# A graph network on one core: 200 edge tiles ranked during the counting, a sixth window sorted, no drain of TensorE between windows

## What was changed

Four things. The first 200 tiles of edges are ranked during the counting, in 50 rounds of four tiles with a matmul, a product, a sum and a one-hot on all four at once, and scattered there. Six windows are sorted, not five: 1570 tiles are ranked in all (1430 before), 1370 of them in the layers; since PSUM holds five windows' ranks at once, the sixth takes the place of the first after a pause of 16 turns. The edge stage then has 319 units (345 before) and 319 chunks (294 before). The drain at the end of a window is gone: ScalarE waits for the window's last matmul instead. In the last normalisation the squares go to ScalarE and the final product to GpSimd. Some small matmuls of the counting write to another PSUM bank and are read later.

```diff
-SORTED = 5
+SORTED = 6
+RANK_SLOTS = 5
+RANK_COLS = RANK_SLOTS * BLOCKS
...
+EARLY = 200
+ROUNDS = EARLY // STREAMS
...
+EARLY_LOT, ROUND_EVERY = 48, 5
+ROUND_LOT = {EARLY_LOT + ROUND_EVERY * r: r for r in range(ROUNDS + 1)}
...
-        for b in range(0, BLOCKS, step):
-            blocks = list(range(b, min(b + step, BLOCKS)))
+        b = 0
+        while b < BLOCKS:
+            n = min(step, BLOCKS - b)
+            if 0 < (BLOCKS - b - n) * tiles <= CHUNK_TILES // 2:
+                n -= 1
+            blocks = list(range(b, b + n))
...
+            def put_round(r):
...
+                pool.wait_ge(s_erow, r + 1)
+                for t in range(r * STREAMS, (r + 1) * STREAMS):
+                    g = t // GRAN
+                    pool.wait_ge(s_take[g % 2], TAKE0[g % 2] + 16 * (g // 2 + 1))
+                    G.indirect_dma_start(out=sorted_recs[:, :], out_offset=bass.IndirectOffsetOnAxis(ap=early_rows[:, t:t + 1].bitcast(I32), axis=0),
+                                         in_=early_taken[g % EARLY_BUFFERS][:, t % GRAN, :], in_offset=None).then_inc(s_put[g % PUTS], 16)
...
+            def early_rank(r):
...
+                    dve.wait_ge(s_eturn, r + 1)
+                    V.tensor_tensor(early_product, early_ps, early_hot[r % 2], ALU.mult).then_inc(s_eread, 1)
...
+                    link(V.tensor_reduce(rows, early_product.rearrange("p (s c) -> p s c", s=STREAMS), axis=AX.X, op=ALU.add))
+                    V.tensor_scalar(rows.bitcast(I32), rows, float(SORTED_ROWS - 1), 0.0, ALU.min, ALU.max).then_inc(s_erow, 1)
...
+            def early_round(r):
...
+                    pe.wait_ge(s_eread, r)
+                    for s in range(STREAMS):
+                        cells = slice(s * BLOCKS, (s + 1) * BLOCKS)
+                        last = M(early_ps[:, cells], early_after[:, s % 2, :], early_hot[(r - 1) % 2][:, cells], start=False, stop=True,
+                                 skip_group_check=True)
+                if r < ROUNDS:
+                    pe.wait_ge(s_ehot, r + 1)
+                    for s in range(STREAMS):
+                        cells = slice(s * BLOCKS, (s + 1) * BLOCKS)
+                        last = M(early_ps[:, cells], early_before[:, s % 2, :], early_hot[r % 2][:, cells], start=False, stop=True,
+                                 skip_group_check=True)
...
-                act.wait_ge(s_dwin, m + 1)
+                act.wait_ge(s_step, STEP0 + PIECE_MARK[m, PIECES - 1])
...
-                pe.drain().then_inc(s_dwin, 1)
```

More of the change, by code:

```diff
@@ L198 @@
 X_TURN = ROWS_TURN + 2
-X_AT = min(n for n, item in enumerate(ITEMS) if item.half == ORDER[X_TURN])
-X_STEP = 24
+X_CHUNK = -(-min(n for n, item in enumerate(ITEMS) if item.half == ORDER[X_TURN]) // P)
+X_AT = X_CHUNK * P + TURN_AT
+TOP_AT, POWER_AT = (c * P + TURN_AT + 40 for c in (X_CHUNK, X_CHUNK + 1))
 def halves_of(w):
@@ L270, with slot_of, tile_at, early_take_turn @@
 SORTED_ROWS = BUCKET_ROW[SORTED] + LATER_TILES * P
-FLAG_AFTER = (RANKED + STREAMS) // RANKS + 1
+EARLY = 200
+ROUNDS = EARLY // STREAMS
+EARLY_TAKES = EARLY // GRAN
+EARLY_BUFFERS = 4
+assert EARLY % (2 * GRAN) == 0 and EARLY <= FIRST_GRANULE[1] * GRAN
+RENEW_AT = END_GRANULE[1] * GRAN + 40
+FLUSH, REST_SLOTS = STREAMS, 8
+PAUSE = FLUSH + REST_SLOTS + STREAMS
+RENEWED = BLOCKS + 1
+RENEW_SLOT = RENEW_AT - EARLY
+assert END_GRANULE[1] * GRAN <= RENEW_AT <= FIRST_GRANULE[RANK_SLOTS] * GRAN
+SLOT_END = RANKED - EARLY + PAUSE
+FLAG_AFTER = (SLOT_END + STREAMS) // RANKS + 1
+def slot_of(t):
+    return t - EARLY + (PAUSE if t >= RENEW_AT else 0)
+def tile_at(slot):
+    if slot < RENEW_SLOT:
+        return slot + EARLY
+    return slot + EARLY - PAUSE if RENEW_SLOT + PAUSE <= slot < SLOT_END else None
+EARLY_LOT, ROUND_EVERY = 48, 5
+ROUND_LOT = {EARLY_LOT + ROUND_EVERY * r: r for r in range(ROUNDS + 1)}
+READ_LOT = {EARLY_LOT + ROUND_EVERY * r + LOT_BUFFERS: r for r in range(-1, ROUNDS)}
+READ_ITEM = [LOT_LIST[EARLY_LOT + ROUND_EVERY * r + LOT_BUFFERS].begin for r in range(ROUNDS)]
+PUT_CHUNK = [(n - TURN_AT) // P + STAGES + 2 for n in READ_ITEM]
+assert PUT_CHUNK[-1] < CHUNKS
+ITEMS_TO = [sum(ORDER.index(item.half) <= n for item in ITEMS) for n in range(HALVES)]
+def early_take_turn(g):
+    if g < EARLY_BUFFERS:
+        return 4
+    put = PUT_CHUNK[((g - EARLY_BUFFERS + 1) * GRAN - 1) // STREAMS]
+    return next(n for n in range(HALVES) if ITEMS_TO[n] >= (put - STAGES - 1) * P + TURN_AT + 3 * P // 2)
+EARLY_TAKE_TURN = [early_take_turn(g) for g in range(EARLY_TAKES)]
 LARGEST = 2.0 ** 14
@@ L278 @@
 KEYS_A = 1280
-FILLS, FILLS_A_TURN = -(-BUCKET_ROW[SORTED] * RECORD // P // KEYS_A), 6
+FILLS, FILLS_A_TURN = -(-BUCKET_ROW[SORTED] * RECORD // P // KEYS_A), 8
 TAKE_EVERY = 3.75
 def plan_marks():
-    pieces, ranks, nodes = {}, [], []
+    pieces, ranks, nodes, ends = {}, [], [], []
     marks, turns = 0, 0
@@ L302, in plan_marks, with rank_windows, rank_width, wraps @@
     nodes.append(marks + 1)
[L303 to L310, removed]
+    assert len(ranks) == RANKED - EARLY and len(ends) == 2
+    return pieces, ranks, nodes, ends
+def rank_windows(t):
+    return [w for w in windows_of(t // GRAN) if w <= SORTED]
+def rank_width(t):
+    return sum(1 if w == SORTED else BLOCKS for w in rank_windows(t))
+def wraps(t):
+    return RANK_SLOTS - 1 in rank_windows(t) and RANK_SLOTS in rank_windows(t)
+def rank_cells(row, t):
+    if wraps(t):
+        return row[:, 0:RANK_COLS].rearrange("p (s c) -> p s c", s=RANK_SLOTS)[:, 0:RANK_SLOTS:RANK_SLOTS - 1, :]
+    a = rank_windows(t)[0] % RANK_SLOTS * BLOCKS
+    return row[:, a:a + rank_width(t)]
+def hot_cells(row, t):
+    cells = row[:, 0:rank_width(t)]
+    return cells.rearrange("p (s c) -> p s c", s=2) if wraps(t) else cells
+assert all(len(rank_windows(t)) <= 2 and (not wraps(t) or SORTED not in rank_windows(t)) for t in range(RANKED))
+assert all(RANK_SLOTS not in rank_windows(t) for t in range(RENEW_AT)) and all(min(rank_windows(t)) > 1 for t in range(RENEW_AT, RANKED))
 Chunk = namedtuple("Chunk", "w row tiles blocks begins ends")
@@ L598, in gnn_kernel @@
         s_load = sem("s_load")
+        s_early = sem("s_early")
+        s_ehot = sem("s_ehot")
+        s_eturn = sem("s_eturn")
+        s_eread = sem("s_eread")
+        s_erow = sem("s_erow")
         s_w = sem("s_w")
@@ L838, in _ @@
             for n, half in enumerate(ORDER):
-                if n == 2:
+                if n == 0:
                     sp.wait_ge(s_zero, 2)
-                if n >= 2:
-                    for k in range((n - 2) * FILLS_A_TURN, min((n - 1) * FILLS_A_TURN, FILLS)):
-                        fill(k)
+                for k in range(n * FILLS_A_TURN, min((n + 1) * FILLS_A_TURN, FILLS)):
+                    fill(k)
+                for g in range(EARLY_TAKES):
+                    if EARLY_TAKE_TURN[g] == n:
+                        take_early(g)
                 done += sum(o.half == half for o in OCTETS)
@@ L868, in _ @@
             sp.wait_ge(s_outdeg, 1)
-            take_records(0)
-            take_records(1)
-            taken_now = 2
+            taken_now = EARLY_TAKES
+            for n in range(2):
+                take_records(taken_now)
+                taken_now += 1
             for m, (n, i, w) in enumerate(DENSE):
@@ L910, in sorted_edges @@
             def sorted_edges():
-                for s in range(2):
+                for s in range(PUTS):
                     sp.wait_ge(s_put[s], PUT_END[s])
-                sp.wait_ge(s_dwin, len(DENSE))
+                sp.wait_ge(s_step, STEP0 + PIECE_MARK[len(DENSE) - 1, PIECES - 1])
                 def load_attr(n):
@@ L1008, in _, with select_tables @@
             G.memset(d0_cells(len(ITEMS), SLOTS), 2.0 * NODES).then_inc(s_rows_d0, 1)
+            def select_tables(before_rows, after_rows):
+                for s, (before, after) in enumerate(((ALU.is_gt, ALU.is_ge), (ALU.is_ge, ALU.is_gt))):
+                    G.affine_select(out=before_rows[:, s, :], in_=before_rows[:, s, :], pattern=[[1, P]], compare_op=before,
+                                    fill=0.0, base=0, channel_multiplier=-1)
+                    G.affine_select(out=after_rows[:, s, :], in_=after_rows[:, s, :], pattern=[[-1, P]], compare_op=after,
+                                    fill=0.0, base=0, channel_multiplier=1)
             def near_rows(n):
@@ L1043, in _, with early_tables, item_edges_and_puts @@
             bases(base_check).then_inc(s_tri, 1)
+            def early_tables():
+                pool.wait_ge(s_search, len(SETS))
+                for s, sign in enumerate((1.0, -1.0)):
+                    G.memset(early_before[:, s, :], sign)
+                    G.memset(early_after[:, s, :], sign).then_inc(s_early, 1)
+                pool.wait_ge(s_early, 2)
+                select_tables(early_before, early_after)
+                for s in range(STREAMS):
+                    last = G.iota(early_base[:, s * BLOCKS:(s + 1) * BLOCKS], [[BUCKET_TILES[0] * P, BLOCKS]],
```

(86 more changed lines are left out.)

230 lines of the change are left out of this document (160 added, 70 removed).

## The computation

```python
# part 1: three graph convolutions
x0 = x
for W, b in layers:                       # 3 layers
    h = x * out_norm[:, None]
    agg = segment_sum(h[src], dst) * in_norm[:, None]
    x = elu(agg @ W + b)
x = layernorm(x0 + x)
# part 2: a convolution with edge attributes
msg = relu(x[src] + edge_attr @ W_edge.T + b_edge)
h = (x + segment_sum(msg, dst)) @ W1.T + b1
h = relu(batchnorm(h)) @ W2.T + b2
out = layernorm(x + h)
```

## The kernel as it stood

| | us |
|---|---|
| median of 3 runs (7573.07 to 7594.44) | 7583.28 |
| the profiled execution's own time | 7578.38 |
| its span | 7576.6 |
| TensorE busy in it (73%) | 5545.4 |
| VectorE busy (55%) | 4187.1 |
| GpSimd busy (51%) | 3847.8 |
| ScalarE busy (30%) | 2265.4 |

### Profiler output for the unedited kernel

How to read it: one execution, slowest core, us unless ns; L and a number is a source line. 1 busy time by engine, 2 the same in 40 slices (tenths; PEclk the granted TensorE clock), 3 DMA queues, 4 the chain that set the end, 5 groups by cost and what they waited for, 6 DMA issues and landing times. The chain is left out here.

```text
span 7576.6 us, 110208 instructions
## 1 busy us (share of the span) xinstructions
PE 5545.4 (73%) x39640; PEld 3189.3 (42%) x39684; DVE 4187.1 (55%) x13606; ACT 2265.4 (30%) x4057; POOL 3847.8 (51%) x3824
## 2 busy tenths in 40 slices
PE   5899999987777767777777764666666666666666
PEld 3466666764333333333333322333333333333334
DVE  5689877996333333333343113656666655555556
ACT  2788888851000000000001111223323322222222
POOL 6133333751544444445544555555555566655552
PEclk8999999998888888898888886888888887877777
DMA  3432434424555555556556641111111111111111
GB/s 103 172 122 113 149 141 141 139 90 138 181 175 185 179 157 180 180 186 197 168 178 198 209 164 28 33 31 32 32 33 33 33 31 32 32 31 31 31 32 32
DMA packets 438372, 825.00 MB, mean 109 GB/s; under 512 B 161667, under 2 KB 267153, under 8 KB 431121
## 3 DMA queue, kind: packets, MB, share of 16 engines
q1 hardware_dynamic: 305310, 710.67, 28.3%
q0 software_dynamic: 117952, 81.54, 5.7%
q10 hardware_dynamic: 14562, 25.66, 1.2%
HBM read 621.34 MB, written 196.13 MB: 108 GB/s over the span
## 5 line engine op out<-in xcount | busy, mean ns | idle before, releaser
L1113 POOL DMA_INDIRECT rows_f<-table,src_key x1725 | 1704.3, 988 | 1168.7 <-DVE rows_f L1713 680.9
L1078 POOL DMA_INDIRECT sorted_recs<-onehot,rows x1280 | 1232.1, 963 | 1347.1 <-DMA onehot<-edge_recs_dram 844.4
L2253 PE MATMUL banks<-wide,rows_f 128*128 128x512 fp8e4 (+1 forms) x4900 | 1286.6, 406 | 306.5 <-issue 304.4
L1936 ACT ACTIVATE wide<-banks 128x784 fp8e4<-128x784 f32 x1563 | 1206.5, 825 | 403.0 <-PE banks L2175 300.1
L1025 POOL DMA_INDIRECT onehot<-edge_runs_dram,rows_f x472 | 665.8, 1411 | 924.9 <-DVE onehot L1217 763.8
L2342 PE MATMUL banks<-w_edge_blk,rows 80*128 80x320 f32 x690 | 348.3, 595 | 820.9 <-DVE rows_f L1713 614.8
L1505 DVE SCALAR_TENSOR_TENSOR onehot<-banks,onehot 128x98 f16<-128x98 f32 (+2 forms) x1113 | 295.1, 265 | 1058.4 <-PE banks L2235 479.1
L1706 DVE TENSOR_SCALAR rows_f<-banks,iota_p 128x512 f16<-128x512 f32 x294 | 220.7, 751 | 1154.5 <-remote 751.8
L2140 PE MATMUL banks<-wide,onehot 128*128 128x392 fp8e4 x3125 | 787.6, 332 | 11.6 <-issue 11.4
L2253 PEld LDWEIGHTS banks<-wide,rows_f 128*128 128x128 f16 x4900 | 460.6, 104 | 776.3 <-issue 476.7
L2175 PE MATMUL banks<-rows_f 128*128 128x196 f16 (+2 forms) x5011 | 674.3, 257 | 139.5 <-ACT wide L1936 80.2
(11 more groups left out here) (350 smaller groups left out, 8232.2 us busy)
## 6 DMA issues: line engine op xcount, KB each, us to landing
wide<-counts SPq DMA_DIRECT2D x504, 896.0 KB
counts<-wide SPq DMA_DIRECT2D x49, 3136.0 KB
rows_f<-table,src_key POOLq DMA_INDIRECT x1725
sorted_recs<-onehot,rows POOLq DMA_INDIRECT x1280
sorted_recs<-rows SPq DMA_DIRECT2D x28, 640.0 KB
rows<-attr_dram SPq DMA_DIRECT2D x345, 40.0 KB
onehot<-edge_recs_dram SPq DMA_DIRECT2D x143, 90.0 KB
agg_a<-attr_dram ACTq DMA_DIRECT2D x50, 250.0 KB
```

The source lines that it names most:

```text
L1078: G.indirect_dma_start(out=sorted_recs[:, :], out_offset=bass.IndirectOffsetOnAxis(ap=keys_of(t, t + 1).bitcast(I32), axis=0), in_=taken[g ...
L1113: G.indirect_dma_start(out=g_rows[:, n % ROW_RING, k, :], out_offset=None, in_=table32[:, :], in_offset=bass.IndirectOffsetOnAxis(ap=src_k ...
L1936: A.activation(win_counts[o.half % 2][:, :, d0:d0 + o.quads * QUAD].rearrange("p b (q c) -> p b q c", c=QUAD), counted, ACT.Copy, scale=UN ...
L2253: last = M(acc_d[m % 2].rearrange("p (h d) -> p h d", h=2)[:, 0:h, :], layer_rows[n][:, block, :], pieces[:, PLACE[k], 0:h, c * HALF:(c + ...
```

## Forecast, written ahead of the run

It took TensorE as full in the counting and chunk steps, not GpSimd's gathers, as setting the edge stage. Counting +40, ranking -35, drains -75, edge stage +127, normalisation -5 gave +52 us: 7635 us, range 7470 to 7730.

## Measured

The edit saved 2.4% of the run time.

The change makes the kernel faster: 7400.8 us (median of 8 runs, 7383.8 to 7437.6) against 7586.8 us for the kernel before in the same comparison, a ratio of 0.9764 with a 95% interval of 0.9742 to 0.9787. The forecast was 7635 us and slower.

The account below looks back on a forecast made before the run.

Parts of the forecast that it names:

- the edge stage's +127 us: Edge stage: 25 more chunk steps at 8.72 us, less 51 steps without a chunk at 1.78 us, make it 127 us slower.
- GpSimd isn't the limit: Edge stage: the 130 gathers saved are on GpSimd, which waits for VectorE there, so they were given no gain.
- forecast +40: Counting: eight small matmuls in each of 50 early rounds, about 0.1 us each, add 40 us on a full TensorE.
- the 200 scatters run on GpSimd, which has time: Counting: the early scatters were given no cost of their own within the +40 us.
- forecast -110: Layers: -35 us for 60 fewer ranked tiles and -75 us for the drains removed.
- its two terms: Layers: 60 fewer ranked tiles at 0.65 us, less the pause, -35 us; drains, 1 us a window over 75 windows, -75 us.
- The strongest rival of the prediction: Windows' drains: 4 us each over 75 windows, -300 us, kernel about 7410 us; no chance of its own, faster overall 0.34.
- 5 were forecast: Last normalisation: sharing it with ScalarE and GpSimd gives about -5 us.

## Looking back

### Why the prediction was wrong

The main cause of the measured outcome is that the edge stage pays for its gathers far more than for its chunks. A step there has a unit (five tiles of edges, whose source rows GpSimd gathers one tile at a time) and mostly a chunk (six or eight tiles of sorted edges, whose source rows TensorE chooses by matmul). The change took 130 gathers out of the stage, and it became 163 us shorter, 1.25 us a gather, which is the spacing of gathers on GpSimd (0.95 us and 0.30 us between two). GpSimd's gathering, unit by unit, took 2125 us before and 1975 us after, 150 less; its pauses between units came to 748 and 731 us. With one gather of five left out, and nothing else changed, the edge stage of the kernel before fell by 383 us, 1.11 us a gather; with four of five left out it fell by 1116 us, and then VectorE was busy 1616 of 1668 us. The granted clock of TensorE rose with each of these, from 0.80 to 0.86 in the stage by the change, to 0.87 with one gather left out and to 1.00 with four, so a part of each gain may be the clock's; no run separates the two.

**The step that failed is the edge stage's +127 us**, and in it two claims. The first was that a step without a chunk costs 1.78 us and one with a chunk 8.72 us. The 1.78 us is right as a row and wrong as a price: it ends before the next unit's wait, the next step took 13.5 us, and over the trace the steps after such a step took 12.1 us where others took 8.9. Moving all 51 of them to the end of the stage left its length the same (2779.9 against 2784.3 us), where prices of 2.4 and 8.9 us promised 150 us. There a step without a chunk took 6.66 us and one with a chunk 8.33 us, so a chunk adds 1.7 us and not 7. With these two prices the prediction's own sum has the right sign and nearly the right size: 25 x 8.33 - 51 x 6.66 = -131 us, where the stage fell by 163 us in the change, and by 145 and 139 us in the changed kernel with its drains put back or with nine in ten of its early scatters left out. The second was that GpSimd isn't the limit, since it waits for VectorE. It does, 2.48 us in a typical step, but in 167 of 292 steps before and 231 of 317 after VectorE in its turn goes on 0.8 to 1.4 us after the fifth gather. The two go round as in a ring, and the longest part of the ring is the gathers, 6.24 of 8.72 us. An engine that waits in every round of a ring may still be the part that sets its length.

Why VectorE and ScalarE mostly go on only when the gathers end isn't shown. It isn't the rows gathered, which are for a unit five steps later. No row has them wait for a gather; the rows name TensorE or nothing that is known ("remote"), and in the program both wait for a semaphore of TensorE there. The trace's record of that semaphore tells which signal comes late: the one that VectorE waits for is given at 6006.07 us, and at 6030.65 us in the step of 13.5 us, while TensorE's matmuls that give it are recorded as ended at 6002.94 and 6021.71 us. The Trainium skill, in "Perfetto Trace Analysis", section "Tensor Engine Instruction (MATMUL, LD_WEIGHTS)", says that the end shown for a matmul is an estimate worked out from its size and not an observation; the page of the profile says the same, so these records cannot tell whether TensorE or only its signal was late. What was shown is the size of the effect, and that in these steps it reaches VectorE through TensorE's signal; how the gathers hold that up stays open.

**The counting: +145 us, forecast +40.** The step "the 200 scatters run on GpSimd, which has time" failed. GpSimd had time, but the others stood still in its runs of scatters. With one scatter in ten kept and the rounds whole, the counting was 73 us shorter than with all of them (1845.2 against 1918.6 us to the first matmul of the layers, 1794 to 1805 us without the change). A stall of the changed kernel looks like this in the timeline:

```profile
1189.81 0.99 POOL L1203 DMA_INDIRECT sorted_recs<-tmp  x1 [0.31 <-issue]
1191.10 0.98 POOL L1203 DMA_INDIRECT sorted_recs<-tmp  x1 [0.30 <-issue]
...
1195.92 0.82 ACT L2194 ACTIVATE wide<-banks 128x784 fp8e4<-128x784 f32 x1 [7.24 <-remote]
...
1195.95 0.56 DVE L1527 TENSOR_TENSOR tmp<-banks,tmp 128x392 f32<-128x392 f32 x1 [8.52 <-issue]
...
1196.80 0.87 PE L2469 MATMUL banks<-rows_f 128*128 128x196 f16 x4 [6.32 <-ACT wide L2194]
```

TensorE's signal, which ScalarE and VectorE wait for here, comes at 1195.87 us by the trace's record of the semaphore, while the last of the matmuls that give it is recorded as ended at 1190.15 us. Three engines stand still for 6 to 8.5 us while GpSimd issues gathers and then scatters, and go on within a microsecond of one another, just after the fifth scatter ends (1195.87 us) and before the sixth. The remaining 47 us fit the 40 that were forecast for the rounds, and TensorE was busy 57 us longer in the counting (1558.8 to 1616.1 us); no run took the rounds alone.

**The layers: -125 us, forecast -110.** The sum was near by luck: its two terms were mis-sized, one too small and one too large. Ranking 60 fewer tiles in the layers was to bring 35 us and the removal of the drains 75. With the drains put back into the changed kernel the layers were 88 us shorter than in three kernels with the old ranking and the drains (2646.0 us against 2709 to 2757), and without them another 37 us. The drains do take long; the view of their line in the kernel before gives 4.1 us at the median and up to 20.7:

```profile
L2269 PEldq DRAIN  x75: 1015/4075/20727, 1826.4 to 4587.2; - x75
```

But most of that time is waited again elsewhere. With the drains put back into the changed kernel, TensorE's idle time before the counting matmuls of two of the three layers was 305.0 us, and before most of the ranking matmuls 180.5 us; without drains, in the changed kernel with one scatter in ten of the counting's, it was 111.2 and 359.7 us, the latter mostly a wait for VectorE's one-hot. With the drains alone removed from the kernel before, the layers were 107 us shorter and the kernel only 44 us (a ratio of 0.9944, 0.9922 to 0.9967), as the last scatters then ended 54 us after the layers' last matmul and held the edge stage. In the changed kernel, with 140 tiles more to rank but 200 of them done in the counting, the stage after the layers began 21 us after them. With the drains put back the whole change kept a ratio of 0.9782 (0.9732 to 0.9832), against 0.9764; that is 13 us, with an uncertainty of about 40, so what the drains are worth in the changed kernel isn't settled. The strongest rival of the prediction, that the drain makes 4 us of idle time a window and its removal alone brings 300 us, had the drain's length right (4.1 us) and its worth wrong; that its 7410 us was near the measured 7401 is luck.

The last normalisation, with its squares on ScalarE and its product on GpSimd, came with 2.6 us less after the edge stage (78.9 to 76.3 us, one trace each) where 5 were forecast.

### What to carry to other kernels

Price a step by what the ring of engines needs to come round, over many rounds, and not by one engine's row: a short round that makes the next one long has saved nothing. Count the indirect transfers of GpSimd as a resource of their own, 1.1 to 1.25 us each here, even where GpSimd looks half idle and its waits name another engine. And before a wait is removed from one stage, look what else must be done when that stage ends.

### What the runs showed of the hardware that was not expected

While GpSimd issues a run of indirect transfers, other engines can stand still with no wait on it in the program: ScalarE for 7.24 us and VectorE for 8.52 us in the counting, where both wait for TensorE, and TensorE's signal comes 5.7 us after the recorded end of the last matmul that gives it. In the edge stage the steps of the kernel before that have a chunk, and don't follow one without, last 8.64 us at the median where TensorE's granted clock is 0.95 or more, and 8.74 us where it is 0.55 to 0.75, with 5.0 and 7.6 us of TensorE busy. With only the drains removed these medians are 7.18 and 8.61 us, so a part of the clock isn't ruled out. The eight gathers of a group of edges, which the counting has in both kernels, did not show it: from 900 to 1330 us ScalarE waits 55.2 us for "remote" in the kernel after and has no such wait in the kernel before, or with one scatter in ten.

The Trainium skill, in "SBUF — State Buffer", section "SBUF: two separate sides", says that VectorE and GpSimd lock a pair of ports against each other, and that TensorE and ScalarE never wait there. ScalarE's 7.24 us and TensorE's 6.32 us in the rows above would not come from that lock alone, unless through the engines they wait for; what is late there is TensorE's own signal, and no run here tells what holds it up.
